# Four chained graph layers on one Trainium2 core: merged register loads, one matmul of 24 columns for layer 3's destination logits, and layer 2's one-hot columns loaded from memory

## The chip, the cores and the metric

The kernel runs on one core of a Trainium2 chip. The metric is the device time of one execution in microseconds (us). Six instruction streams run side by side: PE (matmuls, with its weight loads shown as PEld), DVE (vector), ACT (scalar), POOL (issues the indirect gathers here), SP (issues the direct DMAs), and the DMA engines behind POOL and SP. A name with a q (ACTq, PEldq, SPq) is the engine's sequencer: register loads, register arithmetic, DMA issue.

## The reference

There are 6250 nodes of 256 features and 100,000 edges, sorted by destination. Four layers follow one another; the last three walk all edges:

```
x0 = layer 0: a softmax over 4 heads of row x[dst], broadcast over heads
layer 1:  out = segment_sum(h[src] * norm[:, None], dst),   h = x @ W
layer 2:  q, k, v = three projections of layernorm(x);  ep = ef @ We
          scores = einsum(q[dst], k[src] + ep) * scale * ew
          ex = exp(scores - segment_max(scores, dst)[dst])
          out = segment_sum(ex / sum * v[src], dst) @ Wo;  x = x + out;  then an FFN with gelu
layer 3:  xp = x @ W;  a_src, a_dst, a_edge = logits of 8 heads
          alpha = leaky_relu(a_src[src] + a_dst[dst] + a_edge, 0.2)
          out = segment_sum(exp(alpha - max) / sum * xp[src], dst);  layernorm(x + out)
```

## The kernel before

The edges are cut into NS = 832 steps of 128 edges, each step belonging to one tile of 128 destination nodes (NT = 49 tiles). The three edge loops of layers 1, 2 and 3 run over the same steps. Each is written with the helper `ticks` (L72): one loop iteration is U = 32 ticks of one step each, 26 iterations in all, and every engine has its own program whose body emits, tick by tick, the pieces of work with their own lags. 16 steps are a group (G), 4 steps a quad; there are 52 groups and 208 quads. Engines meet by semaphores alone; each runs its instructions in the order in which they were written.

**A step.** POOL gathers 128 source rows into `got` (L669 in layer 1, L1068 in `attention_edges`, which both layer 2, tag e2, `scored`, and layer 3, tag e3, use). PE multiplies them by a one-hot matrix `sel` (128 edges x 128 destinations of the tile) and adds them into one of four PSUM banks (L750, L1281). ACT copies the bank finished by the step before into the accumulator `k.acc` (L799, L1369) and clears another bank (L784, L1334). Which bank and which place of `k.acc` a step uses depends on the data: these offsets lie in a table `k.steps` (four rows OWN, CLEAR, LAST, SLOT, int32), and an engine brings them into registers with `offsets` (its load is L631): 4 values at a time, one quad. ACT has three such loads for each quad (LAST, SLOT, CLEAR), PE one for the bank and in layers 2 and 3 one for the destination tile.

**One-hot matrices.** DVE compares an iota with the destination numbers: `sel` in float32, 128x512 for a quad (L706 in layer 1, L1221 in layers 2 and 3). Layer 1 also makes a bf16 copy `selb` (L711), which PE transposes (L768) and DVE copies to `turned` (L719); SP writes that to memory as `one_hot_rows`. Layers 2 and 3 load it as `selt` (L1047).

**Layer 2, a quad.** DVE adds the edge part to the gathered keys (L1237), ACT turns `selt` to float32 (L1348), PE multiplies it with the queries of the tile (L1302, out `e_pq`), DVE multiplies (L1250, twice) and sums (L1255). Once for each group a chain of small operations between DVE, PE and ACT makes a running maximum, the exponentials (ACT L1358) and a factor by which the open bank is rescaled (DVE L1213, tick LATE = 6 of the second group after). Two groups later than its own ticks, for each quad: DVE makes `sel` (L1221) and the weighted rows `wgt` (L1224); `wgt` frees four slots of `got` (ring of 32) for POOL's next four gathers, and PE's L1281 follows LATE ticks behind.

**Layer 3, a quad.** There is no key. The destination logits come from a table in three bf16 parts; PE multiplies `selt` with 8 columns of each part (L1307, three accumulating matmuls for each step) and DVE adds the result to the source logits (L1101). PE also runs FILL = 2 matmuls on a buffer of zeros ahead of each L1281 (L1279). `sel` and `wgt` lie in a buffer `le_room`, since `xr` holds the layer's input rows.

Between the loops lie projections, normalisations and the FFN. In this trace layer 1's loop is 582 to 1660 us, layer 2's 1909 to 3529, layer 3's 4145 to 5410.

## Time and profile before

| | us |
|---|---|
| median of 3 timed runs (5544.95 to 5550.36) | 5547.19 |
| the profiled execution | 5557.91 |
| its span (first to last instruction) | 5556.1 |
| PE busy / DVE busy / ACT busy / POOL busy | 3654.7 / 3300.9 / 2283.5 / 2913.2 |

No engine is busy for more than two thirds of the whole span, since the stages have different limits; what bounds the kernel is read stage by stage. The granted TensorE clock is 0.860 of full speed on average. Matmul ends are modelled, and "issue" is time for which the profile shows no releaser. DMA carries 124 GB/s over the span and about 165 in layers 1 and 2.

### The profile page before, as it was taken

The page shows a single profiled execution, that of the slowest core. Times are in us where ns is not written, and L with a number is a line of the kernel's source. Part 1 is how long each engine was busy: PE and PEld are TensorE (multiplying, and loading weights), DVE is VectorE, ACT ScalarE, POOL GpSimd, SP SyncE. Part 2 cuts the span into 40 slices and gives each one's busy share as a digit, 9 for nine tenths or more (in the row PEclk, how much of TensorE's full clock was granted, in tenths as well). Part 3 has the DMA queues.
Part 4 walks back from the last instruction along what each step waited for, and adds up shares of the span by engine and source line. Part 5 has one row for each costly group of instructions (what it writes and reads, how often), then busy time and mean ns, then how long its engine had stood idle before and what let it go on. Part 6 is the DMA issues. An engine that isn't in the chain of part 4 may idle for free. (4 is left out here: it accounts for less than half of the span.)

```text
span 5556.1 us, 101114 instructions
## 1 busy us (share of the span) xinstructions
PE 3654.7 (66%) x18328; PEld 2616.0 (47%) x18329; DVE 3300.9 (59%) x7103; ACT 2283.5 (41%) x6607; POOL 2913.2 (52%) x2871
## 2 busy tenths in 40 slices
PE   1033677777773877666666667489977777777770
PEld 0022455554552744444444444279964555555540
DVE  6434455555556588888888788362225555555559
ACT  2123445545542134444444444433334444444443
POOL 2143677777760265555555555140017666666646
PEclk9976899999886878888888898699988988888895
DMA  4321556566552465565555556200024444444431
GB/s 128 86 70 59 146 167 170 166 168 169 166 162 77 128 178 163 171 168 163 169 168 168 160 167 169 84 1 0 0 78 127 119 118 117 117 119 120 118 80 46
DMA packets 488061, 687.82 MB, mean 124 GB/s; under 512 B 196723, under 2 KB 361937, under 8 KB 487597
## 3 DMA queue, kind: packets, MB, share of 16 engines
q0 software_dynamic: 154832, 464.50, 30.5%
q1 hardware_dynamic: 333020, 221.40, 13.4%
q14 instruction: 183, 1.49, 0.1%
q8 instruction: 26, 0.43, 0.0%
HBM read 591.76 MB, written 95.43 MB: 124 GB/s over the span
## 5 line engine op out<-in xcount | busy, mean ns | idle before, releaser
L1068 POOL DMA_INDIRECT e_got<-t_kv,srct x832 | 905.6, 1088 | 674.5 <-DVE xr L1224 480.4
L1068 POOL DMA_INDIRECT e_got<-t_xp,srct x832 | 857.2, 1030 | 368.0 <-issue 239.3
L1369 ACT ACTIVATE acc<-e_sum x1664 | 646.5, 389 | 981.6 <-PE e_sum L1281 681.4
L669 POOL DMA_INDIRECT l_got<-t,srct x832 | 823.7, 990 | 253.6 <-PE l_sum L750 133.8
L750 PE MATMUL l_sum<-l_got,l_sel 128*128 128x256 f32 x1664 | 627.7, 467 | 290.6 <-DMA l_got<-t,srct 258.6
L1281 PE MATMUL e_sum<-xr 128*128 128x264 f32 x1664 | 597.4, 467 | 151.1 <-ACT e_sum L1334 110.6
L1334 ACT ACTIVATE e_sum<-e_zeros 128x264 f32 (+1 forms) x1672 | 653.6, 391 | 24.6 <-POOL e_zeros L1064 21.8
L1281 PE MATMUL e_sum<-le_room 128*128 128x264 f32 x1664 | 589.3, 440 | 0.0
L1302 PE MATMUL e_pq<-acc,xr 128*128 x1664 | 534.7, 453 | 72.9 <-DVE xr L1250 62.4
L799 ACT ACTIVATE acc<-l_sum x832 | 318.1, 382 | 539.1 <-PE l_sum L750 508.7
L1279 PE MATMUL e_sum<-e_idle 128*128 128x248 bf16 x1664 | 353.6, 299 | 244.4 <-ACT e_sum L1334 121.4
L750 PEld LDWEIGHTS l_sum<-l_got,l_sel 128*128 128x128 f32 x1664 | 284.0, 213 | 452.0 <-issue 447.9
L1281 PEld LDWEIGHTS e_sum<-xr 128*128 128x128 f32 x1664 | 319.1, 216 | 297.3 <-issue 255.1
L1302 PEld LDWEIGHTS e_pq<-acc,xr 128*128 128x128 f32 x1664 | 361.8, 229 | 204.5 <-issue 141.9
L719 DVE CAST l_turned<-l_pr 128x512 bf16<-128x512 f32 x208 | 143.8, 691 | 333.3 <-PE l_pr L768 308.5
L1063 POOL MEMSET e_idle<- 128x512 bf16 x2 | 1.0, 524 | 637.3 <-POOLq L1758 430.5
L784 ACT ACTIVATE l_sum<-l_zeros 128x256 f32 (+1 forms) x836 | 320.0, 383 | 11.5 <-POOL l_zeros L665 11.4
L1250 DVE TENSOR_TENSOR xr<-xr,e_pq 128x512 f32<-128x512 f32 x416 | 278.7, 676 | 66.8 <-PE e_pq L1302 56.6
L1237 DVE TENSOR_TENSOR xr<-e_got,xr 128x1024 f32<-128x1024 f32 x208 | 253.5, 1219 | 105.0 <-DMA e_got<-t_kv,srct 104.9
L1281 PEld LDWEIGHTS e_sum<-le_room 128*128 128x128 f32 x1664 | 292.7, 220 | 17.3 <-issue 0.3
L1279 PEld LDWEIGHTS e_sum<-e_idle 128*128 128x128 bf16 x1664 | 120.9, 103 | 365.1 <-issue 314.5
L596 PE MATMUL p_pj_t<-ident,p_pj_z 128*128 128x128 f32 x392 | 82.5, 296 | 305.4 <-ACT p_pj_z L569 303.6
(288 smaller groups left out, 6726.2 us busy)
## 6 DMA issues: line engine op xcount, KB each, us to landing
e_selt<-one_hot_rows SPq DMA_DIRECT2D x416, 128.0 KB, 2.9
l_ef<-in_edge_attr_dram SPq DMA_DIRECT2D x832, 32.0 KB
one_hot_rows<-l_turned SPq DMA_DIRECT2D x208, 128.0 KB
l_got<-t,srct POOLq DMA_INDIRECT x832
layer_edge_part<-l_ep SPq DMA_DIRECT2D x52, 256.0 KB
xr<-layer_edge_part SPq DMA_DIRECT2D x52, 256.0 KB, 3.8
e_got<-t_kv,srct POOLq DMA_INDIRECT x832
e_got<-t_xp,srct POOLq DMA_INDIRECT x832
```

The source lines that it names most:

```text
L669: pool.indirect_dma_start(got[:, t % R, :], None, table, bass.IndirectOffsetOnAxis(k.src[:, t:t + 1], 0)).then_inc(s_got[t % R], 16)
L750: nc.tensor.matmul(banks[:, ds(at[0][u % 4], D)], sel[:, u % 8, :], got[:, u % R, :], start=False, stop=True, skip_group_check=True).then_ ...
L784: clear = lambda at: nc.scalar.activation(banks[:, at], zeros[:, :], ACT.Copy).then_inc(s_clear, 1)
L799: nc.scalar.activation(k.acc[:, ds(at[1][u % 4], D)], banks[:, ds(at[0][u % 4], D)], ACT.Copy).then_inc(s_acc, 1)
L1068: pool.indirect_dma_start(got[:, t % U, :], None, table, bass.IndirectOffsetOnAxis(k.src[:, t:t + 1], 0)).then_inc(s_got[t % U // 4], 16)
L1237: nc.vector.tensor_tensor(prod[:, slot % 8:slot % 8 + 4, :].rearrange("p s (h c) -> p s h c", h=H), got[:, slot:slot + 4, 0:D].rearrange(" ...
L1250: nc.vector.tensor_tensor(two, two, pq[:, m * 512:m * 512 + 2 * D], ALU.mult).then_inc(s_mul, 1)
L1279: nc.tensor.matmul(banks[:, ds(own_bank[0][a % 4] + AW, 512 - AW)], idle[:, 0:P], idle[:, 0:512 - AW], start=False, stop=True, skip_group_ ...
L1281: nc.tensor.matmul(banks[:, ds(own_bank[0][a % 4], AW)], sel[:, a % 16, :], wgt[:, a % 16, :], start=False, stop=True, skip_group_check=Tr ...
L1302: last = nc.tensor.matmul(pq[:, 2 * n * D // 2:2 * n * D // 2 + D], one_hot, k.acc[:, ds(tile + AW, D)], start=True, stop=True)
L1334: clear = lambda at: nc.scalar.activation(banks[:, at], zeros[:, :], ACT.Copy).then_inc(s_clear, 1)
L1369: nc.scalar.activation(k.acc[:, ds(at[1][r % 4], AW)], banks[:, ds(at[0][r % 4], AW)], ACT.Copy).then_inc(s_acc, 1)
```

## The change

**Register loads.** `k.steps` becomes int16 with the rows EVICT, OWN, SLOT, PART; EVICT holds LAST, SLOT and CLEAR interleaved. ACT loads 24 values at once for 8 steps (IN_ACT), PE 16 values for 16 steps (IN_PE). The bank and tile offsets are the same numbers. Counted in the compiled programs, ACT's loop body of one iteration has 245, 282 and 264 instructions in layers 1, 2 and 3 before, and 205, 255 and 219 after.

**Layer 3.** The three parts of the destination logits lie side by side (24 columns), so that one matmul of 24 columns takes the place of three of 8; DVE then sums three values for each logit out of PSUM and adds the source logits in a second instruction. The two fill matmuls of each step go. `sel`, `wgt` and what was in buffers of its own lie in `xr`; the rows that `xr` held are written to memory ahead of the projection and read back after the loop (6272 KB each way).

**Layer 2.** Layer 1 also writes `selb` to memory (128 KB for each quad). SP loads it in layer 2 (128 KB for each quad), and ACT copies it to float32 in place of DVE's compare L1221. PE waits for both `sel` and `wgt`. LATE goes from 6 to 8 in both attention loops, LAG from 40 to 44, and the rescaling factor has two buffers. SP's `ticks` in `attention_edges` has a lag of U, not 2.

```diff
-OWN, CLEAR, LAST, SLOT = 0, 32, 64, 96
+EVICT, OWN, SLOT, PART = 0, 32, 64, 96
+IN_ACT, IN_PE = 8, 16
...
-ROOM = 16 * (P + AW)
-FILL = 2
...
-                bank = lambda row: nc.vector.tensor_scalar(row, row, BANKS - 1, 9, ALU.bitwise_and, ALU.logical_shift_left)
-                own, clear, last, slot = (k.steps[n:n + 1, :] for n in (OWN, CLEAR, LAST, SLOT))
-                v(nc.vector.tensor_scalar(own, all_j[OWN:OWN + 1, :], 0.0, None, ALU.add))
-                v(nc.vector.tensor_scalar(clear, all_j[CLEAR:CLEAR + 1, :], 2.0, None, ALU.add))
...
+                evict = k.steps[EVICT:EVICT + 1, :].rearrange("p (s r) -> p r s", r=3)
+                own, slot, part = (k.steps[n:n + 1, 0:NS] for n in (OWN, SLOT, PART))
+                j_of = lambda n: all_j[n:n + 1, :]
+                v(nc.vector.tensor_scalar(own_j[:, 0, :], j_of(EVICT), 3.0, None, ALU.add))
+                v(nc.vector.tensor_scalar(own_j[:, 1, :], j_of(EVICT), 2.0, None, ALU.add))
+                v(nc.vector.tensor_scalar(own_j[:, :, :], own_j[:, :, :], BANKS - 1, 9, ALU.bitwise_and,
+                                          ALU.logical_shift_left))
+                v(nc.vector.tensor_copy(evict[:, 0, :], own_j[:, 0, :]))
+                v(nc.vector.tensor_scalar(evict[:, 1, :], j_of(EVICT), float(AW), None, ALU.mult))
+                v(nc.vector.tensor_copy(evict[:, 2, :], own_j[:, 1, :]))
...
-    k.steps = sb("steps", [P, NS], I32)
+    k.steps = sb("steps", [P, 3 * NS], I16)
...
+def evictions(nc, k, s):
+
+    v = offsets(nc, k.steps[EVICT:EVICT + 1, ds(s * 3, 3 * IN_ACT)], mybir.EngineType.Activation, (NT - 1) * AW)
+    return [a if n % 3 == 1 else nc.s_assert_within(
+        a, 0, (BANKS - 1) * 512, skip_runtime_bounds_check_because="a bank's number, two bits") for n, a in enumerate(v)]
 
...
                         sp.dma_start(k.selt_dram.ap()[:, ds(f * (4 * P), 4 * P)], turned[:, n, :]).then_inc(s_put[n], 16)
+                        sp.dma_start(k.selb_dram.ap()[:, ds(f * (4 * P), 4 * P)],
+                                     selb[:, n, :, :].rearrange("p s c -> p (s c)")).then_inc(s_put[n], 16)
...
                         wait(dve, s_row, f - 1)
+                        wait(dve, s_put[u // 4 % 2], (it * (U // 8) + u // 8) * 32)
...
-                    if u % 4 == 0:
-                        for n, row in enumerate((LAST, SLOT, CLEAR)):
-                            at[n] = offsets(nc, k.steps[row:row + 1, ds(s, 4)], mybir.EngineType.Activation,
-                                            (NT - 1) * AW if row == SLOT else (BANKS - 1) * 512)
+                    if u % IN_ACT == 0:
+                        at[0] = evictions(nc, k, s)
+                    last, slot, clean = at[0][3 * (u % IN_ACT):3 * (u % IN_ACT) + 3]
                     wait(act, s_mm, s)
                     wait(act, s_acc, s)
-                    nc.scalar.activation(k.acc[:, ds(at[1][u % 4], D)], banks[:, ds(at[0][u % 4], D)], ACT.Copy
-                                         ).then_inc(s_acc, 1)
+                    nc.scalar.activation(k.acc[:, ds(slot, D)], banks[:, ds(last, D)], ACT.Copy).then_inc(s_acc, 1)
                     act.wait_ge(s_clear, s + BANKS)
-                    clear(ds(at[2][u % 4], D))
+                    clear(ds(clean, D))
...
-    U, LAG, LATE = 2 * G, 40, 6
+    U = 2 * G
...
+    LATE, RING = 8, 16
+    LAG = -(-(U + LATE + 1) // 4) * 4
...
+                    if scored and (q := quad(it, u, U - 8)):
+                        f, slot, t = q
+                        n = slot // 4 % 4
+                        wait(sp, s_sel, f - 3)
+                        sp.dma_start(selb[:, n, :], k.selb_dram.ap()[:, ds(f * (4 * P), 4 * P)]).then_inc(s_selb[n], 16)
...
-                nc.gpsimd.memset(idle[:, :], 0.0).then_inc(s_zero, 1)
...
-                            nc.vector.tensor_tensor(per_step(lg[:, par, :]), last_cols(par),
-                                                    per_step(pq[:, par * 512:par * 512 + FW]), ALU.add).then_inc(s_stat, 1)
+                            nc.vector.tensor_reduce(
+                                per_step(lg[:, par, :]),
+                                pq[:, par * 512:par * 512 + 3 * FW].rearrange("p (s m h) -> p s h m", m=3, h=H), AX.X,
+                                ALU.add).then_inc(s_stat, 1)
+                            own(b, "parts")
+                            nc.vector.tensor_tensor(per_step(lg[:, par, :]), per_step(lg[:, par, :]), last_cols(par),
+                                                    ALU.add).then_inc(s_stat, 1)
...
+                        if not scored:
+                            nc.vector.tensor_tensor(
+                                sel[:, slot % RING:slot % RING + 4, :], k.iota[:, :].unsqueeze(1).to_broadcast([P, 4, P]),
+                                k.drel[:, ds(t, 4)].unsqueeze(2).to_broadcast([P, 4, P]), ALU.is_equal)
...
-                        if a % 4 == 0 or u == 0:
-                            own_bank[0] = offsets(nc, k.steps[OWN:OWN + 1, ds(t - a % 4, 4)], mybir.EngineType.PE,
-                                                  (BANKS - 1) * 512)
+                        if a % IN_PE == 0 or u == 0:
+                            own_bank[0] = offsets(nc, k.steps[OWN:OWN + 1, ds(t - a % IN_PE, IN_PE)],
+                                                  mybir.EngineType.PE, (BANKS - 1) * 512)
+                        if a % 4 == 0 and scored:
+                            pe.wait_ge(s_sel, it * QB + a // 4 + 1)
                         pe.wait_ge(s_wgt, it * QB + a // 4 + 1)
                         pe.wait_ge(s_clear, t + (BANKS - 1))
                         if a % G == 0:
                             pe.wait_ge(s_scaled, it * 2 + a // G + 1)
-                        for n in range(FILL if not scored else 0):
-                            nc.tensor.matmul(banks[:, ds(own_bank[0][a % 4] + AW, 512 - AW)], idle[:, 0:P],
-                                             idle[:, 0:512 - AW], start=False, stop=True, skip_group_check=True)
-                        nc.tensor.matmul(banks[:, ds(own_bank[0][a % 4], AW)], sel[:, a % 16, :], wgt[:, a % 16, :],
+                        nc.tensor.matmul(banks[:, ds(own_bank[0][a % IN_PE], AW)], sel[:, a % RING, :], wgt[:, a % RING, :],
...
-                                    o = slot // G * 512 + (slot % G + n) * H
-                                    for part_ in range(3):
-                                        last = nc.tensor.matmul(pq[:, o:o + H], one_hot,
-                                                                a_dst[:, ds(tile * H + part_ * (NT * H), H)],
-                                                                start=(part_ == 0), stop=(part_ == 2))
+                                    o = slot // G * 512 + (slot % G + n) * 3 * H
+                                    last = nc.tensor.matmul(pq[:, o:o + 3 * H], one_hot, a_dst[:, ds(tile, 3 * H)],
...
+                    if scored and (q := quad(it, u, U + 1)):
+
+                        f, slot, t = q
+                        n = slot // 4 % 4
+                        act.wait_ge(s_selb[n], 16 * (it * 2 + (u - U - 1) // G + 1))
+                        wait(act, s_mm, t + 4 - RING)
+                        nc.scalar.activation(sel[:, slot % RING:slot % RING + 4, :].rearrange("p s c -> p (s c)"),
+                                             selb[:, n, :], ACT.Copy).then_inc(s_sel, 1)
...
                                                (w3d, None, H, None, [], lambda t: a_dst[:, ds(t * H, H)])])
-                split3(nc, a_dst[:, :], a_parts[:, :], NT * H)
-            with nc.sbuf_tensor("le_room", [P, ROOM], F32) as room:
-                attention_edges(nc, "e3", k, t_xp, 0, a_parts, room[:, :])
+                split3(nc, a_dst[:, :], a_parts[:, :])
+            with nc.Block() as block:
+                @block.sync
+                def _(sp):
+                    sp.wait_ge(s_keep3, 16)
...
-            load(nc, "ld5", [(b3[:, :], spread(bias3)), (g3[:, :], spread(gamma3)), (be3[:, :], spread(beta3))])
+            load(nc, "ld5", [(xrv, k.x_dram.ap()), (b3[:, :], spread(bias3)), (g3[:, :], spread(gamma3)), (be3[:, :], spread(beta3))])
```

PE in layer 3, one step with the destination logits of two others, in the order before (`e_idle` is the buffer of zeros, `le_room` holds `sel` and `wgt`, `a_parts` the three parts of the destination logits, `e_sum` the four banks):

```order
L1279 ISA
L1279 MATMUL e_sum<-e_idle 128x248 x2
L1281 ISA
L1281 MATMUL e_sum<-le_room 128x264
L1307 ISA
L1307 MATMUL e_pq<-a_parts,e_selt 128x8
L1307 ISA
L1307 MATMUL e_pq<-a_parts,e_selt 128x8
L1307 ISA
L1307 MATMUL e_pq<-a_parts,e_selt 128x8
L1307 ISA
L1307 MATMUL e_pq<-a_parts,e_selt 128x8
```

The same place in the order after:

```order
L1304 REGISTER_ALU
L1307 ISA
L1307 MATMUL e_sum<-xr 128x264
L1332 ISA
L1332 MATMUL e_pq<-a_parts,e_selt 128x24
L1332 ISA
L1332 MATMUL e_pq<-a_parts,e_selt 128x24
```

Of the six small matmuls before, the first four are shown. The two fills are gone, and two matmuls of 24 columns stand for the six of 8. The main matmul (128x264) stands where it stood.

ACT in layer 2, the start of a quad in the order before (`e_selt` is the one-hot matrix loaded by SP, `steps` the table of offsets, `acc` the accumulator):

```order
L69 ISA
L1348 ACTIVATE xr<-e_selt 128x512
L631 ISA
L631 TENSOR_LOAD steps
L631 ISA
L631 TENSOR_LOAD steps
L631 ISA
L631 TENSOR_LOAD steps
L1369 ISA
L1369 ACTIVATE acc<-e_sum 128x264
L1371 REGISTER_ALU
L1334 ISA
L1334 ACTIVATE e_sum<-e_zeros 128x264
```

And after, where `e_selb` is the second one-hot matrix:

```order
L1372 ACTIVATE xr<-e_selb 128x512
L638 TENSOR_LOAD steps
L1400 ISA
L1400 ACTIVATE acc<-e_sum 128x264
L1358 ISA
L1358 ACTIVATE e_sum<-xr 128x264
L1400 ISA
L1400 ACTIVATE acc<-e_sum 128x264
L1358 ISA
L1358 ACTIVATE e_sum<-xr 128x264
L1380 ACTIVATE xr<-e_selt 128x512
```

Three register loads for each quad have become one for each second quad, and one copy of 128x512 for each quad has been added.

## Rows read from the trace of the kernel before

**Rows 1.** Busy by window, layers 1, 2, 3: PE, PEld, DVE, ACT, POOL, clock, DMA, GB/s.

```profile
582.00:1660.00 1078.00, 802.88 (x3744) 559.93 (x3744) 556.89 (x1244) 539.70 (x1663) 820.99 (x830) 0.91 0.60 167
1909.00:3529.00 1620.00, 1114.19 (x3744) 736.99 (x3744) 1331.70 (x2288) 686.01 (x1981) 905.61 (x832) 0.85 0.58 165
4145.00:5410.00 1265.00, 941.62 (x6240) 639.57 (x6240) 658.40 (x1612) 571.25 (x1774) 857.24 (x832) 0.88 0.43 116
```

**Rows 2.** Instruction groups of layer 1's loop: count, busy us, mean ns, idle before.

```profile
L669 POOL DMA_INDIRECT l_got<-t,srct x830 | 821.2, 989 | 252.9 <-PE l_sum L750 133.8 <-issue 119.2
...
L799 ACT ACTIVATE acc<-l_sum x831 | 317.7, 382 | 537.6 <-PE l_sum L750 508.7 <-issue 25.4
```

**Rows 3.** Instruction groups of layer 2's loop.

```profile
L1068 POOL DMA_INDIRECT e_got<-t_kv,srct x832 | 905.6, 1088 | 674.5 <-DVE xr L1224 480.4 <-issue 194.1
...
L1255 DVE TENSOR_REDUCE e_lg<-xr 128x32 f32<-128x1024 f32 x208 | 251.0, 1207 | 0.2
L1221 DVE TENSOR_TENSOR xr<-iota,drel 128x512 f32<-128x512 f32 x208 | 141.2, 679 | 56.0 <-ACT e_ex L1358 56.0
L1348 ACT ACTIVATE xr<-e_selt 128x512 f32<-128x512 bf16 x208 | 129.6, 623 | 29.3 <-PE e_pq L1302 26.3 <-DMA e_selt<-one_hot_rows 2.9
```

**Rows 4.** Wait of DVE in layer 2's loop: total us, times, longest.

```profile
DVE xr L1237 <- DMA e_got<-t_kv,srct: 104.9, 81, 9.4
```

**Rows 5.** Timeline at a loop edge of layer 2: start, duration, instruction, idle before.

```profile
3305.32 0.31 ACT L1358 ACTIVATE e_ex<-e_lg 128x128 f32<-128x128 f32 x1 [4.68 <-issue]
3305.87 0.69 DVE L1221 TENSOR_TENSOR xr<-iota,drel 128x512 f32<-128x512 f32 x1 [2.91 <-ACT e_ex L1358]
3306.48 1.25 DVE L1224 TENSOR_TENSOR xr<-e_got,e_ex 128x1056 f32<-128x1056 f32 x1
...
3308.00 0.94 POOL L1068 DMA_INDIRECT e_got<-t_kv,srct  x1 [5.75 <-DVE xr L1224]
```

**Rows 6.** Timeline of DVE in layer 2: three successive groups' L1118.

```profile
2700.40 0.25 DVE L1118 TENSOR_TENSOR e_cols<-e_flags,smask 128x32 f32<-128x32 f32 x1
...
2728.55 0.25 DVE L1118 TENSOR_TENSOR e_cols<-e_flags,smask 128x32 f32<-128x32 f32 x1
...
2761.70 0.25 DVE L1118 TENSOR_TENSOR e_cols<-e_flags,smask 128x32 f32<-128x32 f32 x1
```

**Rows 7.** Instruction packets in two windows of 800 us: layer 2, layer 3.

```profile
q14 instruction: 68, 0.56, 0.2%
...
q14 instruction: 5, 0.04, 0.0%
```

**Rows 8.** Register loads: count, duration ns least/median/most, first and last start.

```profile
L631 ACTq TENSOR_LOAD <-steps x2022: 309/479/917, 579.7 to 5406.3; - x184
...
L631 DVEq TENSOR_LOAD <-steps x104: 302/308/549, 1959.1 to 5389.5; - x104
```

**Rows 9.** Instruction groups of layer 3's loop.

```profile
L1068 POOL DMA_INDIRECT e_got<-t_xp,srct x832 | 857.2, 1030 | 368.0 <-issue 239.3 <-DVE le_room L1224 128.8
...
L1279 PE MATMUL e_sum<-e_idle 128*128 128x248 bf16 x1664 | 353.6, 299 | 244.4 <-ACT e_sum L1334 121.4 <-issue 80.8 <-DVE e_sum L1213 38.3
...
L1307 PE MATMUL e_pq<-a_parts,e_selt 128*128 x2496 | 188.9, 172 | 10.4 <-DMA e_selt<-one_hot_rows 8.7 <-issue 1.4
```

**Rows 10.** Wait of DVE in layer 3's loop.

```profile
DVE e_sum L1213 <- PE e_sum L1281: 171.9, 21, 8.3
```

**Rows 11.** Timeline of PE in layer 3 at a low granted clock.

```profile
4514.33 1.09 PE L1281 MATMUL e_sum<-le_room 128*128 128x264 f32 x2
```

**Rows 12.** Direct loads, us to landing, in three windows: layer 2; its end; layer 3's end.

```profile
e_selt<-one_hot_rows SPq DMA_DIRECT2D x207, 128.0 KB, 2.3
...
xr<-rows_kept SPq DMA_DIRECT2D x1, 6272.0 KB, 17.8
...
beta3t<-in_L_gnn_beta_dram SPq DMA_DIRECT2D x1, 128.0 KB, 4.2
```

**Rows 13.** Timeline of DVE in the setup.

```profile
68.79 0.58 DVE L368 TENSOR_SCALAR steps<-all_j 1x832 int32<-1x832 int32 x1
```

More of the change, by code:

```diff
@@ L749, in body @@
                         pe.wait_ge(s_got[u % R], 16 * fills(it, u, U, R) + k.seen[u % R])
-                        nc.tensor.matmul(banks[:, ds(at[0][u % 4], D)], sel[:, u % 8, :], got[:, u % R, :], start=False,
+                        nc.tensor.matmul(banks[:, ds(at[0][u % IN_PE], D)], sel[:, u % 8, :], got[:, u % R, :], start=False,
                                          stop=True, skip_group_check=True).then_inc(s_mm, 1)
@@ L1005, in attention_edges @@
         s_selt = [sem(f"sselt{n}") for n in range(4)]
+        s_selb, s_sel = [sem(f"sselb{n}") for n in range(4)] if scored else None, sem("ssel")
         s_key, s_mul, s_dot = sem("skey"), sem("smul"), sem("sdot")
@@ L1056, in body @@
                         sp.dma_start(flags[:, par, 0:RW], k.runs.ap()[ds(b * FW, FW), :]).then_inc(s_ld[par], 16)
-                ticks(sp, NS, U, 2, body, 2)
+                ticks(sp, NS, U, U, body, 2)
                 for n in range(2):
@@ L1362, in body @@
                         s = it * U + r
-                        if r % 4 == 0 or u == 0:
-                            for n, row in enumerate((LAST, SLOT, CLEAR)):
-                                at[n] = offsets(nc, k.steps[row:row + 1, ds(s - r % 4, 4)], mybir.EngineType.Activation,
-                                                (NT - 1) * AW if row == SLOT else (BANKS - 1) * 512)
+                        if r % IN_ACT == 0 or u == 0:
+                            at[0] = evictions(nc, k, s - r % IN_ACT)
+                        last, slot, clean = at[0][3 * (r % IN_ACT):3 * (r % IN_ACT) + 3]
                         wait(act, s_mm, s)
                         wait(act, s_acc, s)
-                        nc.scalar.activation(k.acc[:, ds(at[1][r % 4], AW)], banks[:, ds(at[0][r % 4], AW)], ACT.Copy
-                                             ).then_inc(s_acc, 1)
+                        nc.scalar.activation(k.acc[:, ds(slot, AW)], banks[:, ds(last, AW)], ACT.Copy).then_inc(s_acc, 1)
                         act.wait_ge(s_clear, s + BANKS)
-                        clear(ds(at[2][r % 4], AW))
+                        clear(ds(clean, AW))
                 ticks(act, NS, U, LAG, body, 2)
@@ L1761, in _ @@
             v = Chain(dve, s_v)
+            a3 = a.rearrange("p (t h) -> p t h", h=H)
             for m in range(3):
-                part = parts[:, m * n:(m + 1) * n]
-                v(nc.vector.tensor_copy(part, a))
-                v(nc.vector.tensor_tensor(a, a, part, ALU.subtract))
+                part = parts.rearrange("p (t m h) -> p t m h", m=3, h=H)[:, :, m, :]
+                v(nc.vector.tensor_copy(part, a3))
+                v(nc.vector.tensor_tensor(a3, a3, part, ALU.subtract))
 def denominators(nc, tag, k, rd):
```

80 lines of the change are left out of this document (43 added, 37 removed).

## The prediction, made before the changed kernel was run

> **What bounds the kernel now.** I read the busy time by window first, then the instruction groups of each edge loop, then the waits, and last the timeline at single places. The span is a sum of stages with different limits, and the change touches three of them [rows 1].
>
> In layer 1's loop (1078 us) POOL issues 830 gathers of 0.989 us and stands idle 252.9 us, 0.305 us before each [rows 2]: 821.2 + 252.9 = 1074 of the 1078 us. The idle pieces are put down to PE or to nothing, but they have one size. POOL's own issue rate sets the pace there, 1.29 us for a step.
>
> In layer 2's loop (1620 us) DVE is busy 1331.7 us, 82% [rows 1]. POOL needs 905.6 us and 832 x 0.305 = 254 us of issue, 1160 in all, and waits 480.4 us for `wgt` (L1224), which frees its slots [rows 3]. DVE in turn waits 104.9 us for gathers to land (L1237) [rows 4] and 56.0 us at L1221 for ACT's exponentials [rows 3]. So neither is the bound alone: they hold each other in a ring (`wgt` frees slots, four gathers, landing, the key addition L1237, and on to the next `wgt`). One stall comes from outside that ring. Successive groups take 28.15 and 33.15 us in turn [rows 6], and the longer one holds the edge of the loop. There ACT stands for 4.68 us for no releaser, DVE's L1221 2.91 us for ACT's L1358, and POOL's next gather 5.75 us for DVE [rows 5]. Packets of instructions arrive 68 times in a window of layer 2 and 5 times in an equal one of layer 3 [rows 7]. The body that ACT runs has 282 instructions in layer 2, 264 in layer 3 and 245 in layer 1. I read the stall as ACT's program being fetched anew at each loop edge, with a body between 264 and 282 instructions as the point at which that begins.
>
> In layer 3's loop (1265 us) POOL's busy and issue time are 857.2 + 239.3 = 1096.5 us, and its waits for L1224 are 128.8 [rows 9]. These come when DVE's rescaling L1213 stands behind PE's matmuls, 171.9 us in 21 waits, the longest 8.3 [rows 10]. PE is busy 941.6 us at a granted clock of 0.88 [rows 1].
>
> **Layer 2, the refill.** ACT's body falls to 255 instructions, under the 264 that shows no stall. What goes is at least the wait that DVE shows (56.0 us) and at most the difference of the two groups, 5.0 x 26 iterations = 130 us. Layer 1's and layer 3's loops show no such stall, but part of a difference between groups could have another source, so I take 95, about midway.
>
> **Layer 2, the compare.** L1221 costs DVE 0.679 us of busy time, and 0.61 us from its start to that of L1224 (3305.87 to 3306.48) [rows 5], so 0.6 x 208 = 125 us if DVE alone were the bound. In the ring the removal shortens one turn by 0.6 us while a turn spans two quads: 0.3 x 208 = 62 us. The 81 waits of L1237 for landings (of 208) say that the ring is often the later one, so I take 62 and keep 125 as the other end.
>
> **Layer 2, what is added.** ACT gets a copy like L1348: 0.623 x 208 = 130 us on an engine with 686 us of 1620 busy, and loses five of each six register loads. SP loads 128 KB more for each quad, 27 MB beside 165 GB/s x 1620 us = 267 MB, so the DMA share goes from 0.58 to about 0.64. A like load lands in 2.3 us [rows 12] and is issued many ticks ahead, so it is not waited for. What it can do is delay the gathers, at 0 to 10% of a quad's 7.8 us; I take 0.1 us a quad, 20 us. Layer 2 together: -95 - 62 + 20 = **-137 us**.
>
> **Register loads.** Four values take 479 ns in the median and 309 at least on ACT, one value 308 and 302 on DVE [rows 8]. A load of 24 values is in no row. Its lower bound is 0.31 us (the number of values costs nothing) and its upper one 6 x 0.48 = 2.9 us (the same as the six loads it replaces); the equal minima put it near the lower one, and I take 0.5. Either way ACT doesn't lose, and since ACT is busy half the time in layers 1 and 3 I book nothing for it beyond the shorter body. The Trainium skill (Runtime: NRT & Kernel Launch, section Instruction fetch mechanics) says that a register load costs about 200 ns for each register, in bulk too. By that, 24 values would cost 4.8 us as against 0.8 for four; the median of 479 ns for four disagrees with it.
>
> **Layer 3.** The fills (353.6 us of PE) and two thirds of the 2496 small matmuls (188.9 us) go [rows 9]. Without them PE's stream is the main matmul and one small one a step, and L1213 finds the matmuls it waits for done earlier. The limit after that is POOL: 1096.5 us and the ramps, so at most 128.8 us go. DVE gets a reduction out of PSUM of 384 columns for each group; the nearest row is L1255 with 1.207 us for 1024 columns [rows 3], so below 1.2 us in 24, on an engine busy 658 of 1265 us. It lengthens the chain to the exponentials a little. I take **-110 us** (80 to 125).
>
> **Layer 1.** SP stores 128 KB more a quad, and DVE's L711 must find the store of two quads before landed: two quads are 10.3 us, a load of that size takes 2.3. POOL's rate stays: 0, at most +10.
>
> **Fixed parts.** The rows reloaded after layer 3 take 17.8 us to land in place of 4.2 for the last of three small loads [rows 12]: +13. Their store runs beside the projection, with two more block barriers: +4. The setup has 10 chained DVE operations in place of 7, at 0.58 us and more where they write strided [rows 13]: +4. Together **+21**.
>
> **The sum.** -137 - 110 + 0 + 21 = -226 us, on the profiled execution's 5557.91. That execution lies 10.7 us above the median of 5547.19; on the scale of the median the forecast is 5547 - 226 = **5321 us**. Its own range is 5265 to 5370, from the bounds of its terms, which won't all fall to one side.
>
> **Rivals.**
>
> *DVE is the bound of layer 2 after all.* Then the refill gives 130 and the compare 125: 5547 - 255 + 20 - 110 + 21 = 5223. For it speaks the 82%; against it the 81 waits for landings.
>
> *Landing binds layer 2.* DVE is ready sooner and L1237 waits that much longer for the gathers. The compare gives nothing: 5547 - 75 - 110 + 21 = 5383. The 104.9 us in rows 4 would grow by about 60 or more.
>
> *The refill stays*, since what decides is not the length of ACT's body, or because the body lies otherwise in memory: 5547 - 42 - 110 + 21 = 5416.
>
> *The change is slower: the new load stands in the ring.* SP's load of `selb` shares the DMA engines with the last gather of each quad. If that gather lands later by the time of a whole load beside others, 4.2 us [rows 12], a turn grows by that and each quad by 2.1: +437 - 157 = +280 in layer 2, 5547 + 280 - 110 + 21 = 5738. It decides from 2.4 us of delay on (2.4 / 2 x 208 = 250 us against 157 + 110 - 21 = 246). For it: a quad has four gathers and `selt` already, and L1237 shows waits up to 9.4 us. Against it: the DMA engines are idle 42% of that time.
>
> *Layer 3 gains nothing*, because without the fills PE stays at its lower clock of 1.2 GHz. The pair of passes takes 1.09 us there [rows 11], and PE, ACT's copy and the clearing follow each other. 5547 - 137 + 21 = 5431. Against it: 1.09 us and one small matmul are less than POOL's 1.33 us a step, with four banks between PE and ACT.
>
> *A register load is paid for each value.* Worst by rows 8: 917 / 4 = 229 ns a value, 5.5 us for 24. ACT then needs 16 x 0.382 [rows 2] + 5.5 = 11.6 us for 8 steps. In layer 1 that stands against 8 x 1.29 = 10.35 of POOL: +130 over 104 such blocks. In layer 3 it stands against 1265 / 104 = 12.2 now, which leaves -60. Layer 2 needs 14.1 with four copies of 0.623, against 1620 / 104 = 15.6 now, and keeps -137. 5547 + 130 - 60 - 137 + 21 = 5501. By the rule quoted above (4.8 us) layer 1 would lose about 57 us and the rest would stand: 5378.
>
> **How the numbers follow.** Forecast 0.56, DVE bound 0.13, landing 0.11, refill stays 0.06, slower by the new load 0.04, layer 3 without gain 0.05, loads paid by value 0.05. The range of 5215 to 5425 holds the forecast, the landing case, most of the refill case and two thirds of the DVE case, some 0.80. A measurement of this kernel can tell about 0.2%, 11 us, from no change. All cases but the slower one lie below that; since its price starts at zero and mishaps of several kinds can add up, I give faster 0.92, the same 0.03, slower 0.05.
>
> **What the profile of the changed kernel would show.** The refill: L1358's idle "issue" of 4 to 5 us gone, instruction packets in layer 2 as few as in layer 3, and equal groups. The compare: no DVE instruction there, and L1237's waits between 105 (DVE bound) and above 165 (landing bound). The load: a landing of `selb` near 2.3 us, and L1237's longest waits as now. The register loads: their median on ACT near 0.5 us. Layer 3: POOL's wait for L1224 from 128.8 to some 20, and groups of 21.4 us each (16 x 1.335). Layer 1: 1078 us again. The forecast is wrong if layer 2 takes more than 1560 us or less than 1400, or layer 3 more than 1200.

## The result: 16% slower, by register loads of 5 and 4 us

The changed kernel takes 6432.03 us in the median (6422.93 to 6443.73, 4 runs) against 5546.07 (5543.57 to 5550.36, 4 runs): a ratio of 1.160, 95% interval 1.157 to 1.162. The forecast was 5321 and the range 5215 to 5425, so the prediction was wrong in sign and size. The profiled execution has a span of 6441.9 us.

The busy time by window for layers 1, 2 and 3 of the changed kernel (PE, PEld, DVE, ACT, POOL, granted clock, DMA share, GB/s), to be read against [rows 1]:

```profile
571.00:1874.00 1303.00, 813.03 (x3744) 639.41 (x3744) 557.87 (x1248) 530.34 (x1669) 824.14 (x832) 0.79 0.56 159
2122.00:3992.00 1870.00, 1162.41 (x3744) 796.34 (x3744) 1203.99 (x2081) 775.24 (x2190) 887.51 (x832) 0.81 0.54 157
4612.00:6282.00 1670.00, 994.98 (x2912) 611.82 (x2912) 687.49 (x1664) 563.01 (x1774) 855.28 (x833) 0.56 0.32 88
```

All three loops got longer, by about 220, 250 and 405 us. In layer 1 POOL, DVE and ACT have the busy time they had, and PE has 10 us more at a lower granted clock (0.79, 0.91 before). So its loop, which neither the missing fills nor the compare of layer 2 touches, got 20% longer by waits. The register loads say which (least, median, most in ns), against [rows 8]:

```profile
L638 PEldq TENSOR_LOAD <-steps x362: 3785/3962/4642, 570.5 to 6258.2; - x181
L638 ACTq TENSOR_LOAD <-steps x362: 5013/5059/6716, 572.1 to 6269.2; - x181
```

The 24 values take ACT 5.06 us and the 16 values PE 3.96 us. The page counts no register load as busy, so it shows as idle time with the releaser "issue". Here is the timeline of layer 1 around one of each (start, duration, instruction, idle before):

```profile
1205.00 0.38 ACT L802 ACTIVATE l_sum<-l_zeros 128x256 f32 x1
...
1205.54 0.69 PE L768 MATMUL l_sum<-l_got,l_sel 128*128 128x256 f32 x2 [0.31 <-ACT l_sum L802]
...
1206.48 0.64 PE L768 MATMUL l_sum<-l_got,l_sel 128*128 128x256 f32 x2
...
1211.65 0.38 ACT L816 ACTIVATE acc<-l_sum  x1 [6.27 <-issue]
...
1212.57 2.07 PE L768 MATMUL l_sum<-l_got,l_sel 128*128 128x256 f32 x4 [5.24 <-ACT l_sum L802]
...
1214.06 0.94 POOL L683 DMA_INDIRECT l_got<-t,srct  x1 [2.12 <-PE l_sum L768]
...
1215.10 0.69 DVE L736 CAST l_turned<-l_pr 128x512 bf16<-128x512 f32 x1 [6.52 <-PE l_pr L786]
...
1217.87 0.38 ACT L802 ACTIVATE l_sum<-l_zeros 128x256 f32 x1
...
1222.34 1.08 PE L768 MATMUL l_sum<-l_got,l_sel 128*128 128x256 f32 x2 [4.23 <-issue]
...
1223.69 0.95 POOL L683 DMA_INDIRECT l_got<-t,srct  x1 [1.90 <-PE l_sum L768]
...
1223.93 0.38 ACT L816 ACTIVATE acc<-l_sum  x1 [5.68 <-PE l_sum L768]
```

ACT stands 6.27 us, most of it at its load. After ACT's last clear PE makes two more steps (1205.54 and 1206.48; x2 is one step, as a float32 matmul has two records here), runs out of cleared banks and waits 5.24 us for ACT. POOL, the engine that set the pace, runs out of free slots and waits 2.12 us. Ten us later PE stands at its own load (4.23), and POOL waits for it (1.90). ACT's 5.68 us are put down to PE too, but ACT has then made eight copies since its last load and loads its next 24 values in that time (5.06 us). So in this window one of ACT's loads stops PE, and the next falls together with PE's own.

One thing that the forecast wanted of the shorter body came. The stall at layer 2's loop edge is gone: instruction packets in a window of 800 us of layer 2 (2400 to 3200) fell from 68 [rows 7] to this:

```profile
q14 instruction: 3, 0.02, 0.0%
```

### The profile page after: what moved, and what is told of

It is laid out like the page before. It is cut to its first block and busy times, and to the rows that moved or that the text cites. A ratio compares the mean times of both kernels' runs of the same rounds, so it can differ in the third digit from the quotient of the medians.

```text
span 6441.9 us, 88976 instructions
## 1 busy us (share of the span) xinstructions
PE 3767.0 (58%) x15000; PEld 2727.3 (42%) x15001; DVE 3206.2 (50%) x6950; ACT 2353.2 (37%) x6815; POOL 2892.6 (45%) x2869
## 5 line engine op out<-in xcount | busy, mean ns | idle before, releaser
L1307 PE MATMUL e_sum<-xr 128*128 128x264 f32 x3328 | 1523.0, 584 | 833.4 <-ACT e_sum L1358 363.5
L1307 PEld LDWEIGHTS e_sum<-xr 128*128 128x128 f32 x3328 | 800.9, 272 | 1126.7 <-issue 1002.3
L768 PE MATMUL l_sum<-l_got,l_sel 128*128 128x256 f32 x1664 | 657.2, 508 | 501.5 <-ACT l_sum L802 310.8
L816 ACT ACTIVATE acc<-l_sum x832 | 318.0, 382 | 772.0 <-issue 398.8
L768 PEld LDWEIGHTS l_sum<-l_got,l_sel 128*128 128x128 f32 x1664 | 350.5, 248 | 572.9 <-issue 551.7
L1358 ACT ACTIVATE e_sum<-xr 128x264 f32 (+1 forms) x836 | 328.7, 393 | 14.9 <-POOL xr L1085 14.8
L1358 ACT ACTIVATE e_sum<-e_zeros 128x264 f32 (+1 forms) x836 | 327.9, 392 | 7.0 <-POOL e_zeros L1085 7.0
L1332 PEld LDWEIGHTS e_pq<-a_parts,e_selt 128*128 128x128 bf16 x832 | 113.0, 136 | 395.2 <-issue 358.5
L1251 DVE TENSOR_TENSOR xr<-e_got,e_ex 128x1056 f32<-128x1056 f32 x208 | 260.4, 1252 | 0.0
L1251 DVE TENSOR_TENSOR xr<-e_got,xr 128x1056 f32<-128x1056 f32 x208 | 258.6, 1244 | 0.0
L1239 DVE TENSOR_TENSOR e_sum<-e_sum,e_fac 128x264 f32 x104 | 45.9, 442 | 425.0 <-PE e_sum L1307 389.0
```

The costliest lines, as they stand in the source:

```text
L768: nc.tensor.matmul(banks[:, ds(at[0][u % IN_PE], D)], sel[:, u % 8, :], got[:, u % R, :], start=False, stop=True, skip_group_check=True).t ...
L816: nc.scalar.activation(k.acc[:, ds(slot, D)], banks[:, ds(last, D)], ACT.Copy).then_inc(s_acc, 1)
L1251: nc.vector.tensor_tensor(wgt[:, slot % RING:slot % RING + 4, :].rearrange("p s (h c) -> p s h c", h=H), got[:, slot:slot + 4, first:].rea ...
L1307: nc.tensor.matmul(banks[:, ds(own_bank[0][a % IN_PE], AW)], sel[:, a % RING, :], wgt[:, a % RING, :], start=False, stop=True, skip_group_ ...
L1358: clear = lambda at: nc.scalar.activation(banks[:, at], zeros[:, :], ACT.Copy).then_inc(s_clear, 1)
```

## The experiments

In all of them the time is the median, the ratio goes to the kernel before on the same chip (5545.81, 5548.31 or 5559.38 us), and a loop is taken in the profiled execution, from its first gather to its last eviction. Before, the three loops take 1081, 1621 and 1265 us.

### A row of register loads

```diff
+                for n, tile in tiles:     # int32, then int16; n = 1, 2, 4, 6, 8, 12, 16, 24
+                    for m in range(4):
+                        for v in offsets(nc, tile[0:1, 0:n], mybir.EngineType.Activation, 1):
+                            at += 1
+                            nc.scalar.activation(sink[0:1, at:at + 1], source[0:1, ds(v, 1)], ACT.Copy)
```

> The kernel before, with a row of register loads on ACT between layers 1 and 2: 1, 2, 4, 6, 8, 12, 16 and 24 values of a table in int32, then the same of a table in int16, four times each, every value used by one tiny copy. In the changed kernel 24 values of int16 took 5.06 us and 16 on PE 3.96, where 4 values of int32 took 0.48. Theory A (the type): int32 stays short for all sizes (24 values about 1 us, as wide reads), int16 costs about 0.21 us a value (4 values 0.85 us, 24 values 5.1). Theory B (the number): both types alike, short up to 4 values and then about 0.21 us for each, 24 values 5.1 us in both. Theory C (a step at some size): flat at about 0.5 us up to a size, then a jump to several us.

The loads by tile (word is int32, half is int16; all is 24 values; one execution, of 5623.51 us with the rows in it):

```profile
L632 ACTq TENSOR_LOAD <-word_one x4: 280/284/293, 1652.4 to 1653.6; - x4
L632 ACTq TENSOR_LOAD <-word_two x4: 488/490/490, 1654.0 to 1656.1; - x4
L632 ACTq TENSOR_LOAD <-word_four x4: 307/310/313, 1656.9 to 1659.3; - x4
L632 ACTq TENSOR_LOAD <-word_eight x4: 542/551/553, 1665.5 to 1669.9; - x4
L632 ACTq TENSOR_LOAD <-word_all x4: 1481/1494/1497, 1689.9 to 1702.0; - x4
...
L632 ACTq TENSOR_LOAD <-half_one x4: 259/260/265, 1705.9 to 1707.1; - x4
L632 ACTq TENSOR_LOAD <-half_four x4: 881/881/884, 1710.2 to 1714.1; - x4
L632 ACTq TENSOR_LOAD <-half_all x4: 5012/5016/5018, 1768.8 to 1791.2; - x4
```

Theory A holds, though 24 words cost more than its 1 us. In int16 each value costs its own 0.207 us ((5.016 - 0.260) / 23). In int32 four values cost 0.31 us, hardly more than one, and each further four 0.24 ((1.494 - 0.310) / 5). Two words cost more than four (0.49), so words seem to be fetched four at a time where four are there, and singly otherwise. The change took 24 values in six loads (6 x 0.31 to 0.48 us) and made one of 5.06 us out of them. The interleaved table has 3 x 832 values in a row, 4992 bytes in int16 and 9984 in int32, where the table before had 3328.

### The loads alone, in the kernel before

```diff
+IN_ACT, IN_PE = 8, 16
...
+    k.steps = sb("steps", [P, 3 * NS], I16)
...
+    v = offsets(nc, k.steps[EVICT:EVICT + 1, ds(s * 3, 3 * IN_ACT)], mybir.EngineType.Activation, (NT - 1) * AW)
...
+                            own_bank[0] = offsets(nc, k.steps[OWN:OWN + 1, ds(t - a % IN_PE, IN_PE)],
+                                                  mybir.EngineType.PE, (BANKS - 1) * 512)
```

> The kernel before with the register loads of the change alone (int16 table, 24 values for 8 steps on ACT, 16 for 16 steps on PE), its setup included; all else as before, the fills too. If the loads are what slows layer 1, its loop takes about 1300 us in place of 1080; if the second store of one-hot columns does it, 1080. Layer 2 loses its stall at the loop edge and gets the blocks of 5 us: between 1600 and 1850 us. Layer 3: if the missing fills and the clock are the cause of its +404 us, it stays within 1265 to 1400 here, with the granted clock near 0.88; if the loads are, it goes to about 1670. Total by loads alone as the main cause: 5546 + 221 + 150 + 150 = about 6070; by loads as no cause: 5450.

It took 6929.79 us, ratio 1.251 (1.249 to 1.253), with loops of 1326, 2102 and 1918 us. Layer 1's loss is here in full without the second store to memory, so that store isn't its cause. Layer 3 loses 653 us with its fills in place, so the missing fills aren't its cause. I had expected 6070; the loads cost the old kernel even more than the changed one.

### The fills alone

```diff
-FILL = 2
+FILL = 0
```

> The kernel before without the two fill matmuls of each step of layer 3 (they add zeros, the output is the same). Clock theory: the granted clock of layer 3 falls from 0.88 to 0.5 and the loop gets longer than 1265 us, by up to 404; total 5600 to 5950. Theory of the forecast: PE gets lighter and the loop falls to about 1155 us, total about 5440.

It took 5560.98 us, ratio 1.003 (1.002 to 1.005). The granted clock of layer 3's loop did fall, from 0.88 to 0.61, and the loop went from 1265 to 1280 us: neither the gain nor the loss expected. Both theories were wrong in size. PE was busy 1005 us with 4576 matmuls, against 942 us with 6240 before [rows 1], so each took longer at the lower clock. That this takes back what the missing matmuls give is my reading; POOL's gathers also got longer here (875.8 us in all, 857.2 before), and the two were not told apart.

### The change without its loads

```diff
-EVICT, OWN, SLOT, PART = 0, 32, 64, 96
-IN_ACT, IN_PE = 8, 16
+OWN, CLEAR, LAST, SLOT = 0, 32, 64, 96
+IN_PE = 4
...
-    k.steps = sb("steps", [P, 3 * NS], I16)
+    k.steps = sb("steps", [P, NS], I32)
...
+    v = [offsets(nc, k.steps[row:row + 1, ds(s, 4)], mybir.EngineType.Activation,
+                 (NT - 1) * AW if row == SLOT else (BANKS - 1) * 512) for row in (LAST, SLOT, CLEAR)]
```

> The changed kernel with the register loads of before (int32, 4 values for 4 steps, three a quad on ACT, tables of before), everything else of the change kept: no fills, one matmul of 24 columns, one-hot columns stored and loaded. If the loads make layer 1's +221 us, its loop returns to about 1080 us; if the second store makes it, it stays at 1300. Layer 2: the forecast without the shorter body, 1620 - 62 + 20 = about 1580 us with the stall at the loop edge back. Layer 3: loads theory 1155 us at a clock that holds; clock theory above 1265 at a granted clock of 0.5. Total between 5450 (all by the loads) and 5850 (clock in layer 3).

It took 5393.82 us, ratio 0.973 (0.971 to 0.975): loops of 1087, 1511 and 1188 us. With the loads of before, the rest of the change is a gain of about 150 us, and the loads are the whole of the loss. Layer 2 took 1511 us with its stall back (73 instruction packets in the window of 2400 to 3200), less than the 1580 expected; layer 3 took 1188, not 1155. In layer 3 POOL waits for DVE no more; this is its group in that loop, against [rows 9]:

```profile
L1082 POOL DMA_INDIRECT e_got<-t_xp,srct x832 | 895.5, 1076 | 253.6 <-issue 253.6
```

895.5 + 253.6 = 1149 us is all of the loop but its ends, so POOL bounds it, as forecast. But a gather takes 1.076 us in the mean and 1.030 before, which is 38 us more. The median gather is 946 ns in both, so it is the slow ones that grew, in number or in length. Why was not tested.

### The fills put back, and the compare put back

```diff
+                        for n in range(2 if not scored else 0):
+                            nc.tensor.matmul(banks[:, ds(own_bank[0][a % IN_PE] + AW, 512 - AW)], idle[:, 0:P], ...)
```

> The changed kernel with the loads of before (5394 us), and the two fill matmuls of each step of layer 3 put back. There the granted clock in layer 3 was 0.71 and the loop took 1188 us. Clock theory: the clock rises to about 0.9 and the loop falls towards POOL's 1100 us, total 5310 to 5370. Rival (PE's load counts, or POOL is the bound already): 5394 or more.

These are the fills, in the changed kernel with the loads of before. It took 5399.68 us (0.973): the clock rose from 0.71 to 0.85 and layer 3 took 1193 us in place of 1188. With POOL as the bound of this loop, neither the fills nor the clock matters in this kernel.

```diff
-                        if not scored:
-                            nc.vector.tensor_tensor(
...
+                        nc.vector.tensor_tensor(
```

> The changed kernel with the loads of before (5394 us), and layer 2's one-hot columns compared on DVE again, with no second store in layer 1 and no load in layer 2. There layer 2 took 1511 us, 110 less than before. If the loaded columns give that, layer 2 goes back to 1600 to 1620 us, total about 5495; if LATE, the two buffers of the factor or the rest give a part of it, it comes out between. Layer 1 shows what the second store costs it: expected nothing (1085 us both).

The compare runs in both attention layers again, and `one_hot_columns` is neither stored nor loaded. It took 5402.7 us (0.973), and layer 2 took 1535 us, not the 1600 to 1620 expected. The loop edge explains it: instruction packets in the window of 2400 to 3200 are 3 here and 73 in the kernel it is compared with, which had the stall. The comparison was mixed, and the clean one is with the last kernel below. Layer 1 took 1080 us, 7 less than with the second store.

### Fewer loads in int32

```diff
-                    if u % 4 == 0:
+                    if u % 8 == 0:
                         for n, row in enumerate((LAST, SLOT, CLEAR)):
-                            at[n] = offsets(nc, k.steps[row:row + 1, ds(s, 4)], ...)
+                            at[n] = offsets(nc, k.steps[row:row + 1, ds(s, 8)], ...)
```

> The kernel before with ACT's three register loads made once for 8 steps with 8 values of int32 each; nothing else is changed. By the row of loads 8 values of int32 cost 0.55 us against 0.31 for 4, so the loads themselves give or take nothing that matters. ACT's loop body falls to 221, 258 and 240 instructions (245, 282, 264 before). Refill theory: the stall of ACT at layer 2's loop edge goes, instruction packets in layer 2 fall to a few, layer 2 gets 56 to 130 us shorter (taken: 95) and the total is about 5450; layers 1 and 3 stay. Rival (the stall has another source, or the ring takes the gain back): the total stays within 5530 to 5546.

It took 5547.39 us, ratio 0.999 (0.998 to 1.000), and two things stand behind this. Layer 2's stall went and the loop fell to 1570 us, 51 less. Layer 3, however, rose to 1316 us, 51 more. Three loads of 0.72 us in the median stand together now (0.48 before), and PE's wait at L1279 for ACT's clearing, 121.4 us before [rows 9], grew:

```profile
PE e_sum L1279 <- ACT e_sum L1334: 207.8, 202, 2.5
```

My expectation that such loads give or take nothing was wrong. It is wrong in layer 2 too: the padded kernel below, with loads of four and no stall either, takes 1541 us there.

> The changed kernel with its offset table in int32, one row for each kind of offset: ACT loads 8 values three times for 8 steps (0.55 us each), PE 16 values for 16 steps (1.02 us). ACT's loop body in layer 2 is 276 instructions (255 in the changed kernel, 300 with loads of 4 values, 282 before). Type theory: the whole slowdown is gone, total at or below the 5394 of loads of 4 values. If 276 is short enough, the stall at layer 2's edge goes too: about 5300. If it isn't: 5370 to 5394. Rival (merging costs by itself, through blocks of 1.7 us on ACT): above 5400.

The same loads in the changed kernel (with 16 int32 values on PE, 1.11 us) took 5391.22 us (0.972): layer 2 at 1494 us, 17 less than with loads of four, layer 3 at 1198, 10 more. But layer 2's stall, which the kernel with loads of four still has, is gone here (4 packets in the window of 2400 to 3200). Against the last kernel below, with loads of four and no stall, layer 2 is 36 us slower and layer 3 is 13. So merging costs time in int32 too, and the missing stall hid it.

### Is it the sum of the loads or the length of one?

```diff
-IN_ACT, IN_PE = 8, 16
+IN_ACT, IN_PE = 4, 4
```

> The changed kernel with its int16 table loaded in smaller pieces: 12 values for 4 steps on ACT (2.54 us by the row of loads), 4 values for 4 steps on PE (0.88). The time in loads for each step is the same as in the changed kernel. If the summed load time of ACT and PE is what costs (ACT: 0.63 us of load and 0.77 of copies a step against POOL's 1.29), the total stays near 6432. If it is the length of one block against the four banks between PE and ACT, it falls by several hundred us, to 5700 to 6100.

It took 5475.27 us, ratio 0.985 (0.983 to 0.986), far below the 5700 to 6100 of the block theory. Its loads and layer 1's window:

```profile
L638 PEldq TENSOR_LOAD <-steps x1040: 982/1161/1344, 577.5 to 5313.4; - x174
L638 ACTq TENSOR_LOAD <-steps x674: 2533/2558/3248, 579.1 to 5313.8; - x169
...
579.00:1660.00 1081.00, 723.61 (x3744) 518.06 (x3744) 562.38 (x1244) 503.29 (x1666) 821.26 (x832) 0.95 0.69 192
```

The values and their type are those of the changed kernel; only the pieces are half (ACT) and a quarter (PE). Layer 1 is back at 1081 us, and the kernel is 957 us faster than the changed one. The time in loads fell by far less: 674 x 2.56 us against 362 x 5.06 on ACT, 1040 x 1.16 against 362 x 3.96 on PE, some 330 us together.

In layer 1 the code says what a block may take. Before its step t PE waits until t + 3 clears are made; four are made ahead, and ACT makes one a step, behind PE. So when ACT stops, PE can start two more steps, at most three; the timeline above shows two. At POOL's pace of 1.29 us a step that is an estimated 2.6 to 3.9 us: a piece of 2.56 us fits, one of 5.06 doesn't. Layers 2 and 3 take 1537 and 1254 us here, against 1458 and 1185 in the last kernel below, so there the pieces (2.56 us on ACT, 1.16 on PE) still cost time.

```diff
-IN_ACT, IN_PE = 8, 16
+IN_ACT, IN_PE = 8, 4
```

> The changed kernel with PE's loads in pieces of 4 int16 values for 4 steps (0.88 us), ACT's 24 values unchanged. If PE's blocks of 3.96 us add to ACT's of 5.06, the total falls by a third or more of the loss, to about 6050 to 6200; if ACT's loads alone set the pace, it stays within 50 us of 6432.

It took 6278.9 us (1.130), with loops of 1407, 1721 and 1541 us. Shorter blocks on PE alone give 153 us, less than the third expected. Halving ACT's blocks as well, from here to the kernel above, gives 804 us, while ACT's time in loads falls by 108 us (362 x 5.06 to 674 x 2.56). This pair has the same loads on PE and no stall in layer 2 in either: it is the length of ACT's block that costs most.

Layer 1 got slower than with PE's long blocks (1302), which I hadn't expected. The waits suggest why: ACT's stops put down to no releaser rise from 67 (398.8 us) to 104 (594.3), one for each of its loads. In the changed kernel a part of them hid behind PE's own load, as in the timeline above; here each one stops PE. No run tested that.

### Where the loop body lies

```diff
+                for n in range(75 if scored else 1):
                     act.wait_ge(s_zero, 2)
```

> The kernel before with 37 more waits on ACT that are already met, ahead of layer 2's loop; the loop body is the same 282 instructions and lies 37 later in ACT's program (999 to 1281 in place of 962 to 1244 in the compiled listing). Of the kernels run, those with a refill in layer 2 have bodies from 962 to 1244 and 961 to 1261, those without from 949 to 1231, 916 to 1192, 917 to 1175 and 886 to 1141. So what decides could be how many blocks of the program a body touches and not its length. Block theory (boundaries 256 apart, one between 975 and 988): this body crosses one boundary, the stall goes, layer 2 takes about 1570 us in place of 1621, and since no load got longer layer 3 stays at 1265: total about 5495. Length theory: 282 instructions keep the stall, total 5546.

It took 5481.2 us, ratio 0.986 (0.985 to 0.988): 78 us gained by 37 instructions that do nothing. Layer 2 takes 1541 us in place of 1621, layer 3 stays at 1270. Instruction packets in the window of 2400 to 3200, and DVE's group L1221, against [rows 3]:

```profile
q14 instruction: 3, 0.02, 0.0%
...
L1221 DVE TENSOR_TENSOR xr<-iota,drel 128x512 f32<-128x512 f32 x208 | 140.7, 676 | 0.4 <-ACT e_ex L1359 0.4
```

The body has its 282 instructions still, so length isn't what decides. By places counted in the compiled programs, a body of 282 has the refill at 962 (68 packets) and not at 949 or 999 (3 and 3), and one of 300 has it at 961 (73) and not at 998 (4). The Trainium skill (Runtime: NRT & Kernel Launch, section Instruction fetch mechanics) says that instructions are refilled in blocks of 256 and that a taken branch to a target outside the current window of two blocks waits for a fetch. With boundaries 256 apart, one of them between 975 and 988, all the bodies of layer 2 counted here fit that: those that cross two boundaries, and so touch three blocks, are fetched anew at each turn. The runs show that the place decides; the 256 is taken from that page and was not measured by itself.

### A version that beats both

```diff
-            attention_edges(nc, "e3", k, t_xp, 0, a_parts, xrv)
+            with nc.sbuf_tensor("le_room", [P, ROOM], F32) as room:
+                attention_edges(nc, "e3", k, t_xp, 0, a_parts, room[:, :])
```

with the int32 loads of four values and the 37 met waits.

> The changed kernel with the int32 table and the loads of before (5394 us, body of 300 instructions from 961 to 1261 with a refill), with 37 met waits ahead of layer 2's loop on ACT (body now 998 to 1298), and with layer 3's sel and wgt in a buffer of their own as before, so that the rows need no store and no reload of 6272 KB. Block theory: the refill goes, layer 2 falls by 16 to 50 us from 1511; the reload gives 14 us. Total 5330 to 5370. Without the block theory: 5375 to 5380.

It took 5330.59 us, ratio 0.959 (0.957 to 0.960). Its windows for the three layers, and POOL's and DVE's groups of layer 2:

```profile
579.00:1672.00 1093.00, 804.81 (x3744) 563.05 (x3744) 560.60 (x1244) 541.33 (x1666) 834.75 (x832) 0.90 0.68 190
1921.00:3379.00 1458.00, 1065.32 (x3744) 738.36 (x3744) 1195.12 (x2080) 777.93 (x2190) 902.10 (x832) 0.89 0.70 201
3994.00:5179.00 1185.00, 839.03 (x2912) 528.91 (x2912) 686.14 (x1664) 558.38 (x1774) 892.75 (x832) 0.70 0.45 124
...
L1083 POOL DMA_INDIRECT e_got<-t_kv,srct x832 | 902.1, 1084 | 514.5 <-DVE xr L1245 307.6 <-issue 207.0
...
L1258 DVE TENSOR_TENSOR xr<-e_got,xr 128x1024 f32<-128x1024 f32 x208 | 252.7, 1215 | 162.6 <-DMA e_got<-t_kv,srct 162.3
```

Layer 2 falls from 1511 to 1458 us with the stall gone, 53 us where the kernel before gained 80. The clean pair for the compare, both without the stall, is 1535 against 1458 us: 77 us for layer 2, less 13 in layer 1 (1080 against 1093). DVE's wait for landings is 162.3 us here, 116.5 in the other of the pair and 104.9 before [rows 4]. Layer 3's rows need no store and no reload here: the time outside the three loops is 1589 us, as before the change.

## Why the prediction was wrong, step by step

**The failed step is the price of a register load.** The prediction set 0.31 and 2.9 us as the bounds of a load of 24 values and took 0.5. It measured 5.06 us, outside both. The upper bound, "the same as the six loads it replaces", took for granted that the values stay what they were. The table's type changed in the same edit, from int32 to int16, and no term or rival asked what that does. PE's loads of 16 values, which measured 3.96 us, had no term at all. And what followed, "since ACT is busy half the time in layers 1 and 3 I book nothing for it", failed with it: the loads cost 1038 us (6432 against 5394). The row of four values [rows 8] was a row of int32, and its equal minima (309 and 302 ns) say only that four words come together. The Trainium skill's rule of about 200 ns for each register (Runtime: NRT & Kernel Launch, section Instruction fetch mechanics) was weighed and set aside on that row. The page speaks of registers loaded from HBM, and this table lies in SBUF; there the runs agree for int16 (0.207 us a value) and disagree for int32 in fours (0.31 us for four).

**The rival of loads paid by value had the cause and the wrong effect.** Its 5.5 us for 24 values is near the 5.06 measured. It came to 5501 us, a gain still, because it left PE's loads out and compared sums: ACT's copies and loads of 8 steps against POOL's time for them. In layer 1 these sums gave +130, and 221 was measured; in layers 2 and 3 they gave gains. What counts is how long the others can run without this engine, and for layer 1 PE's wait for t + 3 clears says it: two or three steps. ACT's loads in pieces of half the size show the difference: 5475 against 6279 us, for 108 us less in loads.

**The refill was right in what it costs and wrong in what decides.** 95 us were taken between 56 and 130; the padded kernel of before gives 80. The point "between 264 and 282 instructions" was wrong: it is the place of the body, which the prediction named only as a rival (0.06). That the change removed the stall was partly luck. Its body lies from 886 to 1141 in the compiled program, and one of the old 282 instructions from 886 would end at 1168 and cross one boundary as well.

**The compare and the new load.** -62 + 20 = -42 was booked for layer 2 and -77 measured. Only that sum was measured: if the load took the booked 20, the compare gave 97, nearer its full 125 than its half. The new load landed in 3.0 us in the median in the changed kernel and in 3.8 with the loads of before, not in 2.3. In layer 1 the loops with the second store take 1 to 15 us more than the 1080 without it, where 0 was taken (at most 10). The slower rival, in which the new load stands in the ring, did not come about: with it layer 2 still gets faster.

**Layer 3.** -110 was forecast and -77 measured (1188 us). POOL is the bound as the prediction said, and its wait of 128.8 us for DVE is gone, but its gathers got longer by 38 us and its issue time by 14, which leaves about those 77. The rival in which the clock takes the gain away is refuted for the kernel with short loads: 0.71 or 0.85, the loop is the same. In the changed kernel itself the clock was 0.56; what share of its 405 us that has was not tried.

**Fixed parts.** +21 was forecast. The time outside the three loops rose from 1589 to 1600 us: +11.

**The sum without the failed step.** The last kernel gains, taken in this order, 1621 - 1541 = 80 for the refill, 6 for LATE and the rest (1541 to 1535) and 77 for the columns in layer 2, and 80 in layer 3, less 12 in layer 1. Its 229 us and the 226 forecast lie close by errors that cancel, which is luck: layer 2's gain was 163, not 137, layer 3's 80, not 110, layer 1 lost 12 where 0 was booked, and the +21 of fixed parts isn't in it, since that kernel leaves the store and the reload out.

## What to carry to other kernels

Price a merged operation by a row of its own size and type; when an edit changes the type as well as the number, they are two unknowns. Where engines hand work to each other over a few buffers, compare the longest single block of each engine with the time that the others can run without it, counted from the waits in the code (here two or three steps with four banks), and only then the sums. Compare two kernels only when the same stalls are in both. And before a loop is shortened to avoid an instruction refill, count where its body begins and ends: in this kernel 37 idle instructions ahead of it did the same.

## What the runs showed of the hardware that was not expected

- A register load from an int16 table costs 0.207 us for each value; from an int32 table four adjacent values cost 0.31 us and each further four 0.24, while two cost 0.49.
- ACT's loop body of 282 instructions costs 80 us more over 26 turns in one place (962 in the compiled program) than in another (999).
- Without its fills layer 3's loop ran at a granted clock of 0.61 in place of 0.88 and was 15 us longer of 1265. With one small matmul a step in place of three and the int32 loads it took 1188 us at 0.71 without the fills and 1193 at 0.85 with them.
- The same values brought to ACT in pieces of 2.56 us and not 5.06 us make the kernel 804 us faster, with PE's loads short in both.
